# Where GpSimd's scatters stand in an attention round: ahead of the attention addition, behind the signal of the second probs-times-v group

**Trace summary.** How to read it: one execution, slowest core, us unless ns; L and a number is a source line. 1 busy time by engine, 2 the same in 40 slices (tenths; PEclk the granted TensorE clock), 3 DMA queues, 4 the chain that set the end, 5 groups by cost and what they waited for, 6 DMA issues and landing times. The chain is left out here.

```text
span 753.4 us, 15043 instructions
## 1 busy us (share of the span) xinstructions
PE 582.1 (77%) x3889; PEld 442.6 (59%) x3889; DVE 539.4 (72%) x1561; ACT 484.2 (64%) x901; POOL 496.2 (66%) x595
## 2 busy tenths in 40 slices
PE   2589898989779888798872009999999999999400
PEld 1366665666556666565642008888888888888300
DVE  6377788998788989888864305777777777777364
ACT  3347788777577777684561008888888888888200
POOL 4633447877777777876788600788888787788700
PEclk9979999999899999998995558999999999999755
DMA  4999997878596798795411684878787778776189
GB/s 92 113 112 142 141 139 145 142 129 148 119 166 124 129 139 146 138 155 107 93 65 46 135 165 141 248 234 248 234 248 244 227 238 242 246 242 218 40 335 333
DMA packets 108134, 127.08 MB, mean 169 GB/s; under 512 B 17453, under 2 KB 87609, under 8 KB 107072
## 3 DMA queue, kind: packets, MB, share of 16 engines
q1 hardware_dynamic: 88064, 104.17, 62.2%
q0 software_dynamic: 9088, 16.94, 8.8%
q10 hardware_dynamic: 10944, 5.52, 3.1%
HBM read 69.26 MB, written 33.72 MB: 137 GB/s over the span
## 5 line engine op out<-in xcount | busy, mean ns | idle before, releaser
L623 POOL DMA_INDIRECT comb<-probs,gate_row x156 | 182.2, 1168 | 46.6 <-issue 45.4
L648 ACT ACTIVATE probs<-ps_st 128x512 f32<-128x512 f32 x256 | 147.4, 594 | 92.6 <-PE ps_st L798 89.9
L978 DVE TENSOR_REDUCE row_max<-ps_max 128x2 f32<-128x512 f32 x256 | 173.4, 684 | 41.8 <-PE ps_max L786 36.7
L786 PE MATMUL ps_max<-k_stack,q_stack 96*128 96x256 f32 x512 | 134.0, 347 | 39.1 <-DVE row_max L978 33.4
L1169 DVE TENSOR_TENSOR k_stack<-probs,k_stack 128x512 fp32r<-128x512 f32 x156 | 108.3, 694 | 63.3 <-ACT k_stack L752 60.8
L578 POOL DMA_INDIRECT slots<-y_row,slot_idx x128 | 125.4, 980 | 36.1 <-issue 34.9
L786 PEld LDWEIGHTS ps_max<-k_stack,q_stack 96*128 96x128 f32 x512 | 82.8, 201 | 89.5 <-DVE row_max L978 57.4
L798 PE MATMUL ps_st<-q_stack,k_stack 128*128 128x256 f32 x512 | 107.0, 292 | 1.7 <-ACT probs L648 1.4
L798 PEld LDWEIGHTS ps_st<-q_stack,k_stack 128*128 128x128 f32 x512 | 81.6, 197 | 6.0 <-ACT probs L648 3.4
L816 PE MATMUL ps_av<-probs,v_aug 128*32 128x256 f32 x1024 | 70.2, 393 | 0.0
L749 ACT ACTIVATE probs<-ps_st,b_cur 128x512 f32<-128x512 f32 x78 | 53.8, 690 | 13.4 <-PE ps_st L910 7.8
(11 more groups left out here) (155 smaller groups left out, 1304.8 us busy)
## 6 DMA issues: line engine op xcount, KB each, us to landing
q_stack<-w_split SPq DMA_DIRECT2D x78, 512.0 KB, 5.0
probs<-slots SPq DMA_DIRECT2D x39, 260.0 KB
q_stack<-q_hi SPq DMA_DIRECT2D x64, 128.0 KB
k_stack<-k_hi SPq DMA_DIRECT2D x64, 128.0 KB
probs<-comb SPq DMA_DIRECT2D x8, 1024.0 KB, 7.9
X<-in_L_attn_x_dram SPq DMA_DIRECT2D x16, 256.0 KB, 4.7
q_stack<-q_lo SPq DMA_DIRECT2D x32, 128.0 KB
k_stack<-k_lo SPq DMA_DIRECT2D x32, 128.0 KB
```

The costliest lines, as they stand in the source:

```text
L623: pool.indirect_dma_start(comb_rows, bass.IndirectOffsetOnAxis(gate_row[r][:, c, 1:2].bitcast(I32), 0), res[par][:, c * P:(c + 1) * P], No ...
L648: act.activation(probs[slot % 2][:, h, :, :], ps_st[h % 2][:], ACT.Exp, scale=DK ** -0.5).then_inc(exp_done, 1)
L786: last = pe.matmul(ps_max[k % 2][:, hh, :], q_stack[slot][0:M_ROW, h, sc * P:(sc + 1) * P], k_stack[slot][0:M_ROW, h, :], start=True, stop ...
L978: dve.tensor_reduce(row_max[slot % 2][:, sc, 2 * hp:2 * hp + 2], ps_max[k % 2][:], AX.X, ALU.max).then_inc(smax_reduced, 1)
```

**Timings so far.**

- time, median of 3 runs: 750.25 us (748.17 to 760.53)
- the profiled execution's own time: 755.17 us
- its span: 753.4 us
- busy: PE, DVE, ACT, POOL: 77%, 72%, 64%, 66%
- window 200 to 300 us: busy PE, DVE, ACT, POOL: 85.66, 87.66, 71.75, 76.34 us
- mean granted TensorE clock in that window, share of full speed: 0.97
- DMA engines busy in that window: 77%
- scatters to `slots` (L578): 128, 980 ns each, 125.4 us busy

**Task.**

```python
def _L0_attn_ref(x, Wq, bq, Wk, bk, Wv, bv, gamma, beta):
    mu = jnp.mean(x, axis=-1, keepdims=True)
    var = jnp.mean(jnp.square(x - mu), axis=-1, keepdims=True)
    xn = (x - mu) * jax.lax.rsqrt(var + LN_EPS) * gamma + beta
    q = (xn @ Wq + bq).reshape(B, S, H, dk).transpose(0, 2, 1, 3)
    k = (xn @ Wk + bk).reshape(B, S, H, dk).transpose(0, 2, 1, 3)
    v = (xn @ Wv + bv).reshape(B, S, H, D).transpose(0, 2, 1, 3)
    scores = jnp.einsum('bhsd,bhtd->bhst', q, k) / jnp.sqrt(jnp.asarray(dk, x.dtype))
    p = jax.nn.softmax(scores, axis=-1)
    att = jnp.einsum('bhst,bhtd->bhsd', p, v)
    return att.reshape(S, B, D, H).sum(axis=-1).reshape(B, S, D)

def _L0_ffn_ref(x, centroids, W1, b1, W2, b2):
    u = x.reshape(b * s, d)
    gates = jax.nn.sigmoid(u @ centroids.T)
    topk_vals, topk_idx = jax.lax.top_k(gates, TOP_K)          # 2 of 8
    mask = jnp.zeros_like(gates).at[jnp.arange(n)[:, None], topk_idx].set(topk_vals)
    gates = mask / jnp.sum(mask, axis=-1, keepdims=True)
    h = jax.nn.gelu(jnp.einsum('nd,edf->enf', u, W1) + b1[:, None, :], approximate=False)
    outs = jnp.einsum('enf,efd->end', h, W2) + b2[:, None, :]
    return jnp.einsum('ne,end->nd', gates, outs).reshape(b, s, d)

x = x + _L0_attn_ref(_layernorm(x), ...)
x = x + _L0_ffn_ref(_layernorm(x), ...)
```

**Patch.** In GpSimd's round the scatters move from behind the second layernorm's `rstd2` and `shift2` to a place ahead of `k_lo` and `att_n`, and wait for the second probs-times-v group of the batch whose `att_n` follows. The k = 0 group of a pair goes out one round later than before, in the odd round, and the k = 1 group in the even round after it; each group has a tick ahead of it, where before only k = 0 had one. One round (40) is added at the end for the last group. ScalarE's copy of `y_row` moves from h = 7 of the even round to h = 6 of the odd round after it.

```diff
--- before.py
+++ after.py
@@ -279,7 +279,7 @@
             with eng.Fori(3, 7) as i:
                 for r in range(4):
                     body(Period(i, r))
-            for j in range(28, 40):
+            for j in range(28, 41):
                 body(Period(j // 4, j % 4))
 
 
@@ -540,6 +540,17 @@
                     pool.tensor_tensor(rstd[:], var_e[:], minus_half[:], ALU.pow).then_inc(rstd_ready, 1)
                     wait(pool, rstd_ready, ln1[0] + 1)
                     pool.tensor_tensor(shift[:], neg_mean[:], rstd[:], ALU.mult).then_inc(shift_ready, 1)
+                k, pr = (0, t.pair(-9)) if t.odd else (1, t.pair(-10))
+                if pr:
+                    n, par_s = pr
+                    wait(pool, slots_known, n + 1)
+                    if t.batch(3):
+                        wait(pool, av_done, 2 * t.batch(3)[0] + 2)
+                    wait(pool, ticked, 2 * n + k)
+                    pool.tensor_tensor(tick[1][:], tick[0][:], tick[0][:], ALU.add).then_inc(ticked, 1)
+                    for c in range(4):
+                        pool.indirect_dma_start(slots, bass.IndirectOffsetOnAxis(slot_idx[par_s][:, k, c:c + 1], 0),
+                                                y_row[par_s][k][:, c, :], None).then_inc(scattered[par_s][k], 16)
                 if not t.odd and t.pair(2):
                     n, par = t.pair(2)
                     lo_part(n, par, k_f32, k_hi, k_lo, k_hi_ready, k_lo_ready)
@@ -566,17 +577,6 @@
                     wait(pool, rstd2_ready, ln2[0] + 1)
                     pool.tensor_tensor(shift2[:], neg_mean2[:], rstd2[:], ALU.mult).then_inc(shift2_ready, 1)
 
-                k, pr = (1, t.pair(-9)) if t.odd else (0, t.pair(-8))
-                if pr and not t.odd:
-
-                    wait(pool, slots_known, pr[0] + 1)
-                    wait(pool, ticked, pr[0])
-                    pool.tensor_tensor(tick[1][:], tick[0][:], tick[0][:], ALU.add).then_inc(ticked, 1)
-                if pr:
-                    n, par_s = pr
-                    for c in range(4):
-                        pool.indirect_dma_start(slots, bass.IndirectOffsetOnAxis(slot_idx[par_s][:, k, c:c + 1], 0),
-                                                y_row[par_s][k][:, c, :], None).then_inc(scattered[par_s][k], 16)
                 if t.r == 1 and t.expert(0) is not None:
                     wait(pool, w1_saved, 32 * t.i)
                     wait(pool, raw1_loaded, 16 * (t.i + 1))
@@ -617,7 +617,7 @@
                     pool.wait_ge(res_ready, n + 1)
                     pool.wait_ge(gate_row_ready, n + 1)
 
-                    pool.wait_ge(ticked, B // 2 + n)
+                    pool.wait_ge(ticked, B + n)
                     pool.tensor_tensor(tick[1][:], tick[0][:], tick[0][:], ALU.add).then_inc(ticked, 1)
                     for c in range(SLOTS // P):
                         pool.indirect_dma_start(
@@ -724,12 +724,13 @@
                         ny, py = ry
                         wait(act, yT_psum, ny + 1)
                         act.activation(yT[:], ps_route[:], ACT.Copy).then_inc(yT_ready, 1)
-                    if h == 7 and ry:
-
-                        wait(act, y_ready, ny + 1)
-                        if not (t.fixed and ny < 2):
-                            act.wait_ge(scattered[py][1], 64 * same_parity(t, -6))
-                        act.activation(y_row[py][1][:, :, 0:D], y_row[py][0][:, :, 0:D], ACT.Copy).then_inc(y_copied, 1)
+                    if h == 6 and rl:
+
+                        nl, pl = rl
+                        wait(act, y_ready, nl + 1)
+                        if not (t.fixed and nl < 2):
+                            act.wait_ge(scattered[pl][1], 64 * same_parity(t, -7))
+                        act.activation(y_row[pl][1][:, :, 0:D], y_row[pl][0][:, :, 0:D], ACT.Copy).then_inc(y_copied, 1)
 
             periods(act, body)
 
```

**After the run.** New time over old: 1.0142, so slower.

The changed kernel takes 761.92 us, median of ten runs (759.2 to 766.82), beside 752.61 us of the kernel before; the ratio is 1.0142, with a 95% interval of 1.0109 to 1.0174. It is slower, and outside the range that was forecast. The profiled execution took 765.31 us, its span is 763.6 us, 10.2 us more than the 753.4 us of the kernel before. Of these 10.2 us, 4.7 lie ahead of the first scatter: one of VectorE's layernorm statistics of X began at 107.64 us before and at 112.37 us here, and by then nothing of what the change moves has run but one copy of y_row on ScalarE, 0.65 us.

What follows compares the result with a forecast made beforehand. The prediction took a ring of waits, not one engine, to bound the attention stage. Ten pairs at 1.9 us gave 19 us; about two thirds, 12 us, was counted, giving 738 us, range 727 to 749 us.

Steps and rivals of the forecast that it cites:

- what held the load of X before: Attention rounds: GpSimd's w_lo stands behind four scatters, delaying SyncE's weight saves and load of X; VectorE waits 17.3 us.
- only two thirds: Ten pairs of rounds at 1.9 us give 19 us; GpSimd's own work and matmul-reduce waits cut it to 12 us.
- w_lo comes earlier: GpSimd's list in an attention pair: w_lo would begin near 210.5 instead of 213.52, some 3.0 us earlier.
- the saves and the load of X follow it, so the 2.23 us of waiting should go: SyncE's queue behind w_lo: saves and load move earlier with it, ending VectorE's 2.23 us idle before its statistics.
- k_lo's 1.28 us: GpSimd's list: k_lo counted as 1.28 us between the scatters and att_n on the way to w_lo.
- The rival that was named: ScalarE stops before rewriting y_row for scatters to land: 2.6 us a pair, 26 us against 17 saved, 759 us; no separate chance.
- the wait for the signal: GpSimd before the even round's scatters: the av signal is at hand by 202 us; no cost counted for it.

**Why the prediction missed.**

The prediction was 738 us, 12 us faster; the kernel became about 10 us slower.

**The main cause.** The change put the scatters of the even round not only behind the split of the expert weights (w_lo, which SyncE saves) but also ahead of k_lo, the low part of k, which SyncE places in the stacks. k_lo leads to the load of X just as the weight split does. SyncE's list is in order: stack placement, saves, then the load of X. The placement waits for k_lo. So the load that was to be freed now hangs on the scatters by another thread, and six stack DMAs (4.02 us from the first to the saves) stand between. Two runs show it. With k_lo put back ahead of the scatters, the changed kernel took the time of before (751.33 us, ratio 1.0006). With k_lo left behind the scatters and only the load of X moved ahead of the placement in SyncE's list, it took 740.47 us, 1.6% faster than before and 3% faster than the change as made; there the load goes out some 13 us earlier, so this run shows that the load's lateness is what costs, and more than undoes it.

**The sizes.** Read from one layernorm statistics of VectorE to the next, as means of eight pairs of rounds (130 to 312 us before, 132 to 321 us with the change):

| step | before, us | changed, us |
|---|---|---|
| statistics to w_lo | 15.26 | 12.19 |
| w_lo to the load of X | 2.84 | 4.47 |
| load of X to the next statistics | 4.69 | 7.01 |
| pair of rounds | 22.78 | 23.67 |

**Right: what held the load of X before.** The prediction said that w_lo, behind four scatters, delays the saves and the load, and that VectorE's 17.3 us of waiting are worth 12 us. With nothing but the weight splits moved ahead of the scatters, the kernel before took 736.44 us, 1.6% less, and the wait for X fell to 3.2 us. The reason given for counting only two thirds was less sound: the pair was put at 24 us and GpSimd's own work at 21.5 us, but the pair takes 22.8 us before, and with k_lo ahead of the scatters and y_row rewritten later it takes 20.7 us, with one tick more on GpSimd's list.

**Right: w_lo comes earlier.** By the table w_lo comes 3.1 us sooner after the statistics, where 3.0 were forecast. That the two agree so closely is partly luck: the forecast was worked out on one pair of 25.35 us, longer than the others, in which w_lo came 17.13 us after the statistics; the pair in its place with the change has 12.09 us.

**The step that failed: "the saves and the load of X follow it, so the 2.23 us of waiting should go".** They follow w_lo at the old distance only while the stack DMAs are already out. In the kernel before they were. Its queue of SyncE shows the last stack DMA of that round 3.9 us ahead of w_lo (213.52):

```profile
209.62 0.62 SPq L406 DMA_DIRECT2D k_stack<-k_lo  x1
...
214.99 0.36 SPq L368 DMA_DIRECT2D w_split<-bv_raw  x1
```

With the change that last stack DMA starts at 218.25, 1.9 us after w_lo began, and the load of X is issued at 220.34. In the mean of the eight pairs the load follows w_lo 1.6 us later than before, so of the 3.1 us only 1.4 are left when it is issued. And then the statistics follow the load 2.3 us later than before. That turns a gain of 1.4 us a pair into a loss of 0.9 us, 7.1 us over the eight pairs. The prediction put both terms at nothing, and VectorE still stood 16.6 us for X. Both terms are as large in the kernel before with the weight splits ahead of the scatters (4.4 and 6.9 us between the same steps). It gains all the same, since there w_lo comes 9.7 us after the statistics, 5.5 us sooner than before and not 3.1.

The load itself takes longer, since it now comes right behind six stack transfers. The part of the profile's page on DMA issues (the last figure is the median in us from issue to landing), changed kernel:

```profile
X<-in_L_attn_x_dram SPq DMA_DIRECT2D x16, 256.0 KB, 6.4
```

Before it was 4.7 us. Two kernels that differ in nothing but k_lo's place show the same. Both have y_row rewritten later, and the loads between 120 and 340 us landed after (k_lo behind the scatters, the last stack DMA issued 2.3 us ahead of the load; then k_lo ahead of them, 4.4 us):

```profile
DMA to landing us min/median/max: 6.7/7.3/8.2
...
DMA to landing us min/median/max: 3.9/4.1/4.3
```

The Trainium skill, page "DMA: Bandwidth & Descriptors", section "Issuing engines are not separate DMA queues", says that all DMAs run on the same 16 engines and interleave; a load that starts beside six others being slower fits that, though no run here took the six transfers away. The prediction had listed k_lo's 1.28 us as a term of GpSimd's list and never asked who waits for k_lo.

**The rival that was named was not the cause.** It said that ScalarE would stop in front of y_row, the rows that the scatters send, for scatters not yet landed, 2.6 us a pair, and gave 759 us. That stop came, nearly to the number: 22.2 us in eight stops, 2.8 us each. But with y_row's rewriting moved two heads later in ScalarE's list the stop vanished and the kernel stayed at 762.02 us. So that its 759 us lies close to the measured 761.92 is luck. ScalarE stood still at the same moment at which VectorE stood waiting for X; a wait under another wait is free. The same edit does pay once k_lo is back ahead of the scatters: 751.33 us becomes 735.09. Its part there is another one: y_row, which waits for GpSimd's shift2, no longer stands ahead of k_hi, for which k_lo waited 17.8 us. What it would bring in the kernel before was not run.

**Not seen: the wait for the signal.** The scatters also wait for the signal of the second probs-times-v group, and the prediction took it to be at hand and put it at nothing. Dropping that wait alone brought the change to 753.78 us, 1.1% less. GpSimd stood at it 3.7 us between 100 and 340 us and 5.4 us in the last rounds, where its list runs back to back up to the expert table. In the traces the kernel without the wait is 11.6 us shorter: 5.7 us of that lie ahead of the first scatter, where the two do the same work and the wait plays no part, 4.2 us in the eight pairs of rounds, 2.8 us behind them, and 1.1 us go the other way in the first pair with scatters. Dropping it from round 28 on brought about 3 us, within the noise of the runs. With the ring cut by the early load of X, dropping it brought nothing. So it is a second part of the loss that shows only with the ring closed; how it acts in the middle rounds stays open. The two repairs don't add up: k_lo's place accounts for all of the loss by itself and the signal for four fifths of it, so they are not separate sums.

**What to carry to other kernels.**

When work is moved ahead of something in an in-order list, follow each thing that it now delays to its consumers, and each consumer's own list to what stands behind it: here k_lo led through SyncE's placements to the very load that the move was meant to free. Read the waits as a ring: if each step starts the moment the one before it ends, and the last leads back to the first, then only shortening or cutting a step of that ring changes the time, and even 22 us of waiting elsewhere can be free. Measure such a ring over many rounds: after the statistics, single pairs show the load of X issued anything from 0.1 us later to 3.7 us earlier than before, and the mean is 1.4 us earlier. After a ring is cut, look for the next one before counting the gain (with k_lo back in place the next ring left just the old time). And look whether two traces differ already ahead of the place where the kernels do: here 4.7 of 10.2 us did.

**What the runs showed of the hardware.**

VectorE's conversion of the slot indices, 128x8 elements, took 0.16 us in the median in the kernel before and up to 1.95 us with the change, with a median of 1.34 us between 100 and 340 us. k_lo on GpSimd now mostly falls on it, and then the two end together, within 0.05 us each time. VectorE and GpSimd in the timeline of the changed kernel:

```profile
164.68 1.75 DVE L1057 CAST slot_idx<-slot_f 128x8 int32<-128x8 f32 x1
...
165.10 1.28 POOL L525 TENSOR_TENSOR k_lo<-k_f,k_hi 128x512 fp32r<-128x512 f32 x1
```

The cast ends at 166.43, k_lo at 166.38. Where k_lo began only after the cast had ended (212.75 and 213.58), the cast took 0.16 us. In the kernel with k_lo ahead of the scatters and y_row later, where k_lo lies elsewhere, the cast takes 0.15 us again. The Trainium skill, page "SBUF — State Buffer", section "SBUF: two separate sides", says that VectorE in its two-port modes and GpSimd take a shared pair of ports exclusively, for a whole instruction. The trace agrees as far as the common end goes, though the cast is shown as started first; whether this cast runs in such a mode no run here shows. This is no explanation of the loss: in the kernel before another small cast (top_f, median 1.02 us) was held up instead, which takes 0.16 us in the changed one.

Executions of the same instructions differ by the granted clock of TensorE. Ahead of the first scatter the changed kernel and the one without the wait for the signal hold the same instructions in the same order. Two pairs of rounds took 41.7 us there in the trace of the changed kernel (from statistics to statistics, 70.69 to 112.37), at a granted clock of 0.91 between 70 and 110 us, and 38.8 us in that of the other (67.84 to 106.64), at 1.00. Why the clock differed is not shown.
